# Two row-fetched tiles per turn of 20 groups in place of one per 12, in a message-passing layer

## The chip, the cores and the metric

One core of one Trainium2 chip runs the whole program. The metric is the device time of one execution in microseconds, lower is better: 2063.98 us before the change, the median of three runs (2063.33 to 2064.05).

## The reference

A graph layer over 6250 nodes (256 features: 64 scalars and 64 three-vectors) and 200,000 edges sorted by destination. For each edge the reference takes the projected features of the source node, weights from a small network of the edge's 16 radial features, and sums the products over the edges of each destination:

```python
up0 = h0 @ W_up0
up1 = jnp.einsum('ncx,cd->ndx', h1, W_up1)
r = jax.nn.silu(edge_rbf @ M1)
r = jax.nn.silu(r @ M2)
r = jax.nn.silu(r @ M3)
tpw = (r @ M4).reshape(-1, 4, C)
x0 = up0[snd]
x1 = up1[snd]
m0e = tpw[:, 0] * x0 * sh0[:, None] + tpw[:, 3] * jnp.einsum('ecx,ex->ec', x1, sh1) * inv3
m1e = tpw[:, 1][:, :, None] * x0[:, :, None] * sh1[:, None, :] + tpw[:, 2][:, :, None] * x1 * sh0[:, None, None]
msg0 = jax.ops.segment_sum(m0e, rcv, num_segments=n)
msg1 = jax.ops.segment_sum(m1e, rcv, num_segments=n)
...
return jnp.concatenate([n0, n1.reshape(n, 3 * C)], -1)
```

What is left out is work per node: linear maps of the sums, a polynomial of them, a norm over all nodes, and at last the residual `x + layer` and a layer norm.

## The kernel before, in words

The 200,000 edges are padded to 196 groups of 1024, a group being 8 tiles of 128 edges; 1563 tiles hold edges. Four groups form a round (49 rounds), and each group uses one of four slots of buffers (`SLOTS`). A first stage projects all nodes and writes the rows `up_rows` to DRAM, 1 KB per node. The main stage (`edges_near`) then takes group after group:

- SP loads the group's source indices, spherical parts and radial features (`load_edges`, L228 and L229) as soon as the products of the group four earlier are done.
- POOL gathers the source rows, one indirect DMA per tile into `X[u][:, t, :]` (L551), after a wait for the group's loads and for the products of the group four earlier, which used that slot.
- TensorE and ScalarE run the edge network (L569, L578, L601 and the activations L702); VectorE multiplies the weights with the gathered rows in four banks of two tiles each (`products`, L775 and L779, the fourth bank last) and makes one-hot tiles (L746, L750); TensorE sums the products with these into strips (L622, L625), moves the strips to nodes (L636), and VectorE adds them to the sums (L789).
- From group 104 on, the node work of finished node tiles is put between the steps, one node tile per round. The last two node tiles and the norms over all nodes come behind the last group.

One tile in 12 groups is not gathered by POOL. It is the eighth tile of the last group of a turn (`in_hand`; `TURN` is three rounds). SP reads its 128 row numbers (`hand_idx`, L518) and issues one DMA per row (`fetch_rows`, L535) into a ninth slot `X[3][:, 8, :]`. The rows go out in 11 bundles, one in each of 11 successive steps of SP, one of 8 rows and ten of 12; the last bundle goes out in SP's step two groups behind the tile's own. VectorE waits for the tile ahead of the fourth bank of that group. There are 16 such tiles.

Each engine has its own program, ordered by hand, and waits by semaphores only. `run_steps` writes it out: turn 0, the turn in which node work begins and the last turn are unrolled, and the turns between stand in two loops. Before, turns 0, 8 and 16 are unrolled (the last has four groups), and the loops are turns 1 to 7 and 9 to 15.

Node tiles use buffers `a`, `a_sq`, `vv` and `b` by a number s: s = 0 for those inside the main stage, s = 1 and s = 2 for the last two.

Of the kernel before, what the change touches and what calls it, by code (L numbers as in the profile page):

```python
# [12 lines left out]
P = 128  # L13
C = 64
J = 4
F = J * C
TG = 8
GE = TG * P
SLOTS = 4
# [14 lines left out]
LATE = 2  # L34


TURN = 3
BUNDLES = SLOTS * TURN - 1
WEIGHT_PARTS = (("w_lin", 9 * C), ("w_self", 2 * P), ("w_back", 2 * P), ("w_m1", P), ("w_m2", P), ("w_m3", P),
                ("w_m4", 2 * F), ("poly0", 5), ("poly1", 4), ("affine", 3))  # L40
WEIGHT_COLUMNS = sum(width for _name, width in WEIGHT_PARTS)
# [2 lines left out]
class Shapes:  # L44


    def __init__(self, nodes, edges):
        self.nodes = nodes
        self.edges = edges
        self.tiles = -(-(nodes + REACH) // (2 * P))  # L50
        self.half = self.tiles * P
        self.chunks = -(-self.tiles // CH)
        self.rows = 2 * self.half
        self.groups = SLOTS * (-(-edges // (GE * SLOTS)))
        self.edge_tiles = self.groups * TG
        self.padded_edges = self.groups * GE
        self.full_tiles = -(-edges // P)
        self.dump = self.rows
        self.sum_rows = self.rows + P

        self.rounds = self.groups // SLOTS
        self.early = self.tiles - LATE
        self.hand_tiles = self.rounds // TURN
        self.node_from = self.rounds - self.early


# [49 lines left out]
    engine.sem_inc(passed, 1)  # L116


def bundle(q):

    return P // 4 * q // BUNDLES * 4, P // 4 * (q + 1) // BUNDLES * 4


def run_steps(engine, step, sz, extra):
# [304 lines left out]
def edges_near(nc, block, path, sz, up_dram, hand_in, load_edges, idx, sh, rbf, loaded, parts, lane_row, rel, strip_at, base_i,  # L429
               sums, eps_col, node):  # L430

    G = sz.groups

    def full(g):

        return min(TG, max(0, sz.full_tiles - g * TG)) if isinstance(g, int) else TG

    def tiles_of(g, b):

        return min(2, max(0, full(g) - first_tile(b)))  # L440

    w_m1, w_m2, w_m3, w_m4 = parts["w_m1"], parts["w_m2"], parts["w_m3"], parts["w_m4"]
    with ExitStack() as ctx:
        def sb(name, shape, dt=F32):
            return ctx.enter_context(nc.sbuf_tensor("near_" + name, shape, dt))
# [4 lines left out]
        def sem(name):  # L450
            return ctx.enter_context(nc.semaphore("near_" + name))

        X = [sb(f"X{s}", [P, TG + (s == SLOTS - 1), F]) for s in range(SLOTS)]
        hand_idx = sb("hand_idx", [1, P], I32)
        hid = sb("hid", [P, 4 * P])
        node.b.append(hid[:, :].rearrange("p (j n) -> p j n", j=J))
        hid3 = [sb(f"hid3_{s}", [P, 4 * P]) for s in range(2)]
        prod = [sb(f"prod{s}", [P, TG, 8, C]) for s in range(2)]  # L460
        hot = [sb(f"hot{s}", [P, TG, 4, NEAR]) for s in range(2)]
# [10 lines left out]
        late_ps = {sz.early: product_banks[3].rearrange("p (b n) -> p b n", b=2),  # L472
                   sz.early + 1: product_banks[0].rearrange("p (b n) -> p b n", b=2)}
        assert tiles_of(G - 1, 3) == 0

        for buffers, last in ((node.a, node.a[0]), (node.a_sq, node.a_sq[0]), (node.vv, node.vv[0]),
                              (node.b, hid3[G % 2][:, :].rearrange("p (j n) -> p j n", j=J))):
# [18 lines left out]
        gathers_cleared, loads_cleared, fetches_cleared = (  # L496
            sem(f"{name}_cleared") for name in ("gathers", "loads", "fetches"))
        cells_cleared = sem("cells_cleared")
        hand_idx_in, by_hand = sem("hand_idx_in"), [sem(f"by_hand{s}") for s in range(2)]

        n_in = 2
        hand_rows = [sum(bundle(q)[1] - bundle(q)[0] for q in range(s, BUNDLES, 2)) for s in range(2)]

        def in_hand(u, m, r):

            return r == TURN - 1 and u == SLOTS - 1 and not (isinstance(m, int) and m >= sz.hand_tiles)

        @block.sync
        def _(sp):
            def step(i, u, k, m, r):  # L510
                g = SLOTS * i + u
                if not (isinstance(g, int) and g < SLOTS):
                    at_least(sp, prod_done, BANKS * (g - SLOTS + 1))
                    clear(sp, loads_cleared)
                    load_edges(sp, g, u)
                phase = SLOTS * r + u
                if phase == 2 and not (isinstance(m, int) and m >= sz.hand_tiles):
                    sp.dma_start(hand_idx[:, :], hand_in[bass.ds(m, 1), :]).then_inc(hand_idx_in, 16)  # L518
                if phase >= SLOTS - 1 and not (isinstance(m, int) and m >= sz.hand_tiles):
                    fetch_rows(m, phase - SLOTS + 1)  # L520
                if phase < 2 and not (isinstance(m, int) and m < 1):
                    fetch_rows(m - 1, BUNDLES - 2 + phase)

            def fetch_rows(n, q):


                if q == 0:
                    sp.wait_ge(hand_idx_in, 16 * (n + 1))
                    clear(sp, fetches_cleared)
                begin, end = bundle(q)  # L530
                _loads, rows = nc.values_load_multi_w_load_instructions(
                    hand_idx[0:1, begin:end], engines=(mybir.EngineType.SP,), min_val=0, max_val=sz.rows - 1,
                    skip_runtime_bounds_check_because="sources are rows of x, as for the gathers")
                for p, row in zip(range(begin, end), rows):
                    sp.dma_start(X[SLOTS - 1][p:p + 1, TG, :],  # L535
                                 up_dram[bass.ds(row, 1), :]).then_inc(by_hand[q % 2], 16)

            with path.fast(sp):
                path.begin(sp)
                run_steps(sp, step, sz, 0)  # L540
                sp.wait_ge(added, G)
# [198 lines left out]
        def _(dve):  # L740
# [20 lines left out]
            def products(g, i, u, m, r, b):  # L761
                n = tiles_of(g, b)
                if n == 0:
                    return
                t = from_t = slice(first_tile(b), first_tile(b) + n)
                if b == 0:
                    turn = TG * TURN - (u == SLOTS - 1)
                    dve.wait_ge(gathered[u], 16 * (turn * m + TG * r + full(g) - in_hand(u, m, r)))
                    at_least(dve, summed, g - 1)
                if b == BANKS - 1 and in_hand(u, m, r):  # L770
                    from_t = slice(TG - 2, TG + 1, 2)
                    for s in range(2):
                        dve.wait_ge(by_hand[s], 16 * hand_rows[s] * (m + 1))
                dve.wait_ge(mm4, BANKS * g + sum(tiles_of(g, q) > 0 for q in range(b + 1)))
                nc.vector.tensor_tensor(prod[u % 2][:, t, 0::7, :], tpw_ps[b][:, 0:n, 0::3, :],  # L775
                                        X[u][:, from_t, 0:C].unsqueeze(2).to_broadcast([P, n, 2, C]), ALU.mult)
                x1 = X[u][:, from_t, C:F].rearrange("p t (k c) -> p t k c", k=3)
                for v in range(2):
                    done = nc.vector.tensor_tensor(prod[u % 2][:, t, 1 + 3 * v:4 + 3 * v, :],  # L779
                                                   tpw_ps[b][:, 0:n, 1 + v:2 + v, :].to_broadcast([P, n, 3, C]),  # L780
                                                   x1, ALU.mult)
                done.then_inc(prod_done, 1)
# [528 lines left out]
class NodeWork:  # L1311
# [3 lines left out]
    def __init__(self, nc, ctx, sz, x, sums, parts, fold_halves):  # L1315
        def sb(name, shape):
            return ctx.enter_context(nc.sbuf_tensor("node_" + name, shape, F32))

        def sem(name):
            return ctx.enter_context(nc.semaphore("node_" + name))  # L1320

        self.nc, self.sums = nc, sums
        self.x = x
        self.w_lin = parts["w_lin"].rearrange("p (v c) -> p v c", v=3)
        self.w_self, self.w_back = (parts[name].rearrange("p (v c) -> p v c", v=2) for name in ("w_self", "w_back"))
        self.poly0, self.poly1 = parts["poly0"], parts["poly1"]
        self.a = [sb(f"a{s}", [P, J, P]) for s in range(2)]
        self.a_sq = [sb(f"a_sq{s}", [P, 3, P]) for s in range(2)]
        self.vv = [sb(f"vv{s}", [P, P]) for s in range(2)]
        self.b = [sb("b0", [P, J, P])]  # L1330


        self.moments = sb("moments", [P, 4, sz.tiles])
        self.centre = sb("centre", [P, 1])
        self.fold_halves = fold_halves
        self.unused = sb("unused", [P, 1])
        self.whole, rest = divmod(sz.nodes, 2 * P)
        self.rest = [min(max(rest - h * P, 0), P) for h in range(2)]
        self.a_done, self.a_out, self.sq_done = sem("a_done"), sem("a_out"), sem("sq_done")
        self.poly_step, self.acc_done, self.b_done = sem("poly_step"), sem("acc_done"), sem("b_done")  # L1340
        self.o_done, self.o_out, self.o_squared = sem("o_done"), sem("o_out"), sem("o_squared")
        self.o_vectors, self.cleared = sem("o_vectors"), sem("cleared")
        self.centre_folded, self.centre_made = sem("centre_folded"), sem("centre_made")
# [394 lines left out]
```

## Time and profile before

| what | value |
|---|---|
| median of three runs | 2063.98 us (2063.33 to 2064.05) |
| the profiled execution | 2059.06 us |
| its span, first to last instruction | 2057.0 us |
| granted TensorE clock, mean | 0.918 |
| gathers of POOL | 1547 |
| rows fetched by SP | 2048 |

The profile is of one execution. Times in it are microseconds from the start of the span. PE is TensorE (PEld its weight loads), DVE is VectorE, ACT is ScalarE, POOL is GpSimd, SP the sync engine; a q behind a name is an engine's sequencer, which issues transfers and waits. "issue" is time in which an engine waited for nothing that the profile shows. A busy time of an engine is a sum over the whole span; whether the engine sets the end is told by the chain of waits, not by its share.

### The profile page before, as it was taken

To read this page: it belongs to the slowest core of one execution; us is meant where nothing else is said; L and a number is where in the kernel's file an instruction comes from. 1 tells how busy PE (TensorE), PEld (TensorE's weight loads), DVE (VectorE), ACT (ScalarE), POOL (GpSimd) and SP (SyncE) were. 2 spreads that over 40 slices of the span, in tenths; PEclk is the share of its full clock that TensorE was granted. 3 is DMA by queue.
4 is the path that set the end of the run, shared out by engine and by line. 5 is a ranking of instruction groups with operands and counts; after the bars stand their busy time and mean duration, and the time that the engine had idled before them with its cause. 6 is when DMAs were issued, how large, how long until landed. Compare 5 with 4: busy or idle time off the path is not lost.

```text
span 2057.0 us, 64055 instructions
## 1 busy us (share of the span) xinstructions
PE 1682.9 (82%) x21415; PEld 1050.0 (51%) x21415; DVE 1481.3 (72%) x3588; ACT 548.7 (27%) x1215; POOL 1474.6 (72%) x1556
## 2 busy tenths in 40 slices
PE   5787888788888778887888988888898898888884
PEld 5444444454444445444545555555555555555554
DVE  4666676666767667676667777778687777778777
ACT  3222222122222212222222323223232232322236
POOL 3777777777777777777777777777777777777730
PEclk8889989888898988999989999999899999999998
DMA  8444444444444444444444444444444444444423
GB/s 319 114 116 118 116 117 116 118 117 116 118 117 117 117 117 117 117 117 117 117 116 116 117 117 119 118 117 117 117 118 117 118 117 117 119 116 118 116 60 128
DMA packets 138339, 248.70 MB, mean 121 GB/s; under 512 B 58864, under 2 KB 86400, under 8 KB 137952
## 3 DMA queue, kind: packets, MB, share of 16 engines
q0 software_dynamic: 74256, 202.87, 34.6%
q1 hardware_dynamic: 57088, 34.46, 5.9%
q10 hardware_dynamic: 6608, 6.55, 0.9%
q8 instruction: 201, 3.29, 0.7%
q14 instruction: 186, 1.52, 0.2%
HBM read 230.64 MB, written 13.11 MB: 118 GB/s over the span
## 4 chain that ended last, share of the span: by engine, by line
POOL 53%; issue 21%; PE 9%; DVE 8%; DMA 5%; ACT 2%; DVEq 1%; POOLq 0%; ACTq 0%; SPq 0%
POOL near_X L551 53%; DVE near_prod L779 4%; DMA near_X<-up_rows,edges 4%; PE near_tpw_ps L601 2%; PE near_layers_ps L578 1%; PE near_sum_ps L625 1%; PE near_sum_ps L622 1%; DVE near_prod L775 1%; PE up_ps L408 1%; PE near_layers_ps L569 1%; PE near_sum_ps L636 1%; DMA x<-x_cm_dram 1%; DVEq L785 0%; PE near_layers_ps L1355 0%; PE near_layers_ps L1420 0%
## 5 line engine op out<-in xcount | busy, mean ns | idle before, releaser
L551 POOL DMA_INDIRECT near_X<-up_rows,edges x1547 | 1462.8, 946 | 504.5 <-issue 492.0
L779 DVE TENSOR_TENSOR near_prod<-near_tpw_ps,near_X 128x384 f32<-128x384 f32 x1564 | 791.7, 548 | 0.0
L775 DVE TENSOR_TENSOR near_prod<-near_tpw_ps,near_X 128x256 f32<-128x256 f32 x782 | 327.2, 418 | 446.5 <-DMA near_X<-up_rows,edges 347.8
L702 ACT ACTIVATE near_hid<-near_layers_ps 128x512 f32<-128x512 f32 x588 | 351.1, 597 | 1064.0 <-PE near_layers_ps L578 970.0
L601 PE MATMUL near_tpw_ps<-table,near_hid 64*128 64x256 f32 x3126 | 502.2, 430 | 13.9 <-DVE near_prod L779 13.4
L622 PE MATMUL near_sum_ps<-near_prod,near_hot 128*24 128x256 f32 x3130 | 267.9, 415 | 246.8 <-DVE sums L789 239.0
L601 PEld LDWEIGHTS near_tpw_ps<-table,near_hid 64*128 64x128 f32 x3126 | 300.8, 200 | 157.9 <-issue 77.1
L625 PE MATMUL near_sum_ps<-near_prod,near_hot 128*24 128x128 f32 x9378 | 361.1, 289 | 0.0
L625 PEld LDWEIGHTS near_sum_ps<-near_prod,near_hot 128*24 128x24 f32 x9378 | 296.8, 110 | 80.6 <-issue 19.8
L578 PE MATMUL near_layers_ps<-near_hid,table 64*64 64x256 f32 x3136 | 290.3, 444 | 3.9 <-ACT near_hid L702 3.9
L622 PEld LDWEIGHTS near_sum_ps<-near_prod,near_hot 128*24 128x24 f32 x3130 | 62.6, 103 | 399.6 <-issue 346.1
L569 PE MATMUL near_layers_ps<-rbf,table 32*128 32x256 f32 x784 | 142.3, 440 | 68.3 <-issue 54.2
L750 DVE TENSOR_TENSOR near_hot<-near_mark_ps,edges 128x768 f32<-128x768 f32 x196 | 187.7, 957 | 6.8
L578 PEld LDWEIGHTS near_layers_ps<-near_hid,table 64*64 64x64 f32 x3136 | 88.1, 143 | 124.2 <-issue 124.2
L707 ACT ACTIVATE near_strips<-near_sum_ps 128x256 f32<-128x256 f32 x196 | 75.3, 384 | 277.0 <-PE near_sum_ps L625 258.3
L636 PEld LDWEIGHTS near_sum_ps<-near_shift,near_strips 128*128 128x128 f32 x784 | 105.5, 195 | 69.5 <-ACT near_strips L707 57.7
L636 PE MATMUL near_sum_ps<-near_shift,near_strips 128*128 128x88 f32 x784 | 136.9, 298 | 1.2 <-ACT near_strips L707 1.0
L569 PEld LDWEIGHTS near_layers_ps<-rbf,table 32*128 32x128 f32 x784 | 60.6, 188 | 112.2 <-issue 90.0
L789 DVE TENSOR_TENSOR sums<-near_sum_ps,sums 128x176 f32 x196 | 66.8, 341 | 58.7 <-PE near_sum_ps L636 39.1
L746 DVE TENSOR_TENSOR near_mark_ps<-near_mark_ps,rel 128x192 f32<-128x192 f32 x196 | 70.5, 360 | 17.9 <-PE near_sum_ps L625 17.1
L757 DVE TENSOR_TENSOR near_shift<-near_mark_ps,strip_at 128x88 f32<-128x88 f32 x196 | 47.4, 242 | 0.0
L1355 PE MATMUL near_layers_ps<-sums,table 128*128 (+1 forms) x368 | 47.2, 281 | 0.0
(154 smaller groups left out, 649.3 us busy)
## 6 DMA issues: line engine op xcount, KB each, us to landing
near_X<-up_rows SPq DMA_DIRECT2D x2048, 1.0 KB
near_X<-up_rows,edges POOLq DMA_INDIRECT x1547
rbf<-rbf_in_dram SPq DMA_DIRECT2D x196, 64.0 KB
x<-x_cm_dram SPq DMA_DIRECT2D x12, 512.0 KB, 14.0
up_rows<-up_sb ACTq DMA_DIRECT2D x12, 512.0 KB, 9.7
out_dram<-fin_y SPq DMA_DIRECT2D x12, 512.0 KB, 2.9
edges<-edges_in_dram SPq DMA_DIRECT2D x196, 20.0 KB
table<-table_dram SPq DMA_DIRECT2D x1, 998.0 KB, 9.7
```

The lines of the kernel that those rows point to most:

```text
L551: pool.indirect_dma_start(out=X[u][:, t, :], out_offset=None, in_=up_dram[:, :], in_offset=bass.IndirectOffsetOnAxis(ap=idx[u][:, t:t + 1] ...
L569: nc.tensor.matmul(hid_ps[:, r, :], w_m1[rows, :], rbf[u][32 * r:32 * (r + 1), :], start=True, stop=True).then_inc(mm1, 1)
L578: nc.tensor.matmul(hid_ps[q * C:(q + 1) * C, h, :], weights[rows, rows], hid[rows, q * 2 * P:(q + 1) * 2 * P], start=True, stop=True).then ...
L601: done = nc.tensor.matmul(tpw_ps[2 * r + h][:, k, :, :], hid3[u % 2][rows, q * P:(q + 1) * P], w_m4[rows, h * F:(h + 1) * F], start=True, ...
L622: done = nc.tensor.matmul(strip_ps[rows, :, :], hot[u % 2][:, t, 0, :], prod[u % 2][:, t, 0:4, :], start=k == 0, stop=tiles_of(g, b) == 0)
L625: done = nc.tensor.matmul(strip_ps[rows, 0:c + 1:c, :], hot[u % 2][:, t, c, :], prod[u % 2][:, t, 3 + c:8:4 - c, :], start=False, stop=k = ...
L636: done = nc.tensor.matmul(node_ps[:, b, :], strips[u % 2][:, b * P:(b + 1) * P], shift[u % 2][:, :], start=True, stop=True)
L702: nc.scalar.activation(out[:, :].rearrange("p (r n) -> p r n", r=2), hid_ps, ACT.Silu).then_inc((act1, act2, act3)[layer], 1)
L707: nc.scalar.activation(strips[u % 2][:, :], sum_ps[:, 0:F], ACT.Copy).then_inc(strips_out, 1)
L750: nc.vector.tensor_tensor(hot[u % 2][:, :, :, :], marks.unsqueeze(2).to_broadcast([P, TG, 4, NEAR]), sh[u][:, :, :].unsqueeze(3).to_broadc ...
L775: nc.vector.tensor_tensor(prod[u % 2][:, t, 0::7, :], tpw_ps[b][:, 0:n, 0::3, :], X[u][:, from_t, 0:C].unsqueeze(2).to_broadcast([P, n, 2, ...
L779: done = nc.vector.tensor_tensor(prod[u % 2][:, t, 1 + 3 * v:4 + 3 * v, :], tpw_ps[b][:, 0:n, 1 + v:2 + v, :].to_broadcast([P, n, 3, C]), ...
```

## The change

A turn is now five rounds, 20 groups, and two tiles of a turn are fetched by SP: the eighth tile of groups 9 and 19 of the turn (`HANDS`), except that neither the last group (195) nor any beyond it is taken. Each tile goes out in ten bundles (12, 12, 12, 12, 16, 12, 12, 12, 12 and 16 rows), in ten successive steps of SP that end, as before, two groups behind the tile's own; so every step of SP has a bundle. The first lies in the ninth slot of `X[1]`, the second in that of `X[3]`, each with two semaphores of its own; the row numbers of the next tile are loaded at the end of the step ahead of its first bundle. With five rounds to a turn, turns 0, 5 and 9 are unrolled (the last has 16 groups), and the loops are turns 1 to 4 and 6 to 8. The second set of `a`, `a_sq` and `vv` has no buffers of its own any more; it lies in a product buffer, that of the groups with an even slot number.

```diff
-TURN = 3
-BUNDLES = SLOTS * TURN - 1
+TURN = 5
+HANDS = (9, 19)
+BY_SP = (0, 1)
+BUNDLES = 10
...
+def bundle(q, of):
+
+    return P // 4 * q // of * 4, P // 4 * (q + 1) // of * 4
+
+
+def hand_at(m, phase, groups):
+
+    if phase not in HANDS or (isinstance(m, int) and SLOTS * TURN * m + phase >= groups - 1):
+        return None
+    j = HANDS.index(phase)
+    return j if j in BY_SP or not (isinstance(m, int) and m < 1) else None
...
-        X = [sb(f"X{s}", [P, TG + (s == SLOTS - 1), F]) for s in range(SLOTS)]
+        X = [sb(f"X{s}", [P, TG + (s in [phase % SLOTS for phase in HANDS]), F]) for s in range(SLOTS)]
...
+        spare = prod[G % 2][:, :, :, :].rearrange("p t k c -> p (t k c)")
+        for buffers, late in ((node.a, spare[:, 0:J * P].rearrange("p (j n) -> p j n", j=J)),
+                              (node.a_sq, spare[:, J * P:7 * P].rearrange("p (j n) -> p j n", j=3)),
+                              (node.vv, spare[:, 7 * P:8 * P]),
+                              (node.b, hid[:, :].rearrange("p (j n) -> p j n", j=J))):
+            buffers.append(late)
...
+        def gathers(u, m, r):
+
+            g = SLOTS * (TURN * m + r) + u
+            mine = [phase for phase in HANDS if phase % SLOTS == u]
+            late = sum(HANDS.index(phase) not in BY_SP for phase in mine) if not (isinstance(m, int) and m < 1) else 0
+            here = TG * r + full(g) - sum(phase <= SLOTS * r + u and hand_at(m, phase, G) is not None for phase in mine)
+            return (TG * TURN - len(mine)) * m + (here + late)
...
-                if phase >= SLOTS - 1 and not (isinstance(m, int) and m >= sz.hand_tiles):
-                    fetch_rows(m, phase - SLOTS + 1)
-                if phase < 2 and not (isinstance(m, int) and m < 1):
-                    fetch_rows(m - 1, BUNDLES - 2 + phase)
+                for j in BY_SP:
+                    q = (phase - HANDS[j] + BUNDLES - 3) % (SLOTS * TURN)
...
+                    if q < BUNDLES:
+                        fetch_rows(j, n, q)
+                for j in BY_SP:
+
+                    if (phase + 1 - HANDS[j] + BUNDLES - 3) % (SLOTS * TURN) == 0 and hand_at(m, HANDS[j], G) is not None:
...
                 for p, row in zip(range(begin, end), rows):
-                    sp.dma_start(X[SLOTS - 1][p:p + 1, TG, :],
-                                 up_dram[bass.ds(row, 1), :]).then_inc(by_hand[q % 2], 16)
+                    sp.dma_start(X[HANDS[j] % SLOTS][p:p + 1, TG, :],
+                                 up_dram[bass.ds(row, 1), :]).then_inc(by_hand[j][q % 2], 16)
...
                 if b == BANKS - 1 and in_hand(u, m, r):
                     from_t = slice(TG - 2, TG + 1, 2)
+                    j = hand_at(m, SLOTS * r + u, G)
                     for s in range(2):
-                        dve.wait_ge(by_hand[s], 16 * hand_rows[s] * (m + 1))
+                        dve.wait_ge(by_hand[j][s], 16 * hand_rows(j, s) * (m + (j in BY_SP)))
...
-        self.a = [sb(f"a{s}", [P, J, P]) for s in range(2)]
-        self.a_sq = [sb(f"a_sq{s}", [P, 3, P]) for s in range(2)]
-        self.vv = [sb(f"vv{s}", [P, P]) for s in range(2)]
+        self.a = [sb("a0", [P, J, P])]
+        self.a_sq = [sb("a_sq0", [P, 3, P])]
+        self.vv = [sb("vv0", [P, P])]
```

The row numbers in DRAM now have two lines per turn.

## Rows read from the trace of the kernel before

**Rows 1.** Page, part 1 (busy us, share, instructions) and part 4 (the chain)

```profile
PE 1682.9 (82%) x21415; PEld 1050.0 (51%) x21415; DVE 1481.3 (72%) x3588; ACT 548.7 (27%) x1215; POOL 1474.6 (72%) x1556
...
POOL 53%; issue 21%; PE 9%; DVE 8%; DMA 5%; ACT 2%; DVEq 1%; POOLq 0%; ACTq 0%; SPq 0%
```

**Rows 2.** Page, part 5: busy us, mean ns of one, idle before and what ended it

```profile
L551 POOL DMA_INDIRECT near_X<-up_rows,edges x1547 | 1462.8, 946 | 504.5 <-issue 492.0
...
L775 DVE TENSOR_TENSOR near_prod<-near_tpw_ps,near_X 128x256 f32<-128x256 f32 x782 | 327.2, 418 | 446.5 <-DMA near_X<-up_rows,edges 347.8
```

**Rows 3.** Waits of POOL: us in total, times, longest us

```profile
POOL near_X L551 <- issue: 492.0, 1506, 33.2
POOL near_X L551 <- DVE near_prod L779: 11.6, 38, 0.3
```

**Rows 4.** Timeline of POOL: start us, us, engine, line, what, idle before

```profile
45.78 1.11 POOL L551 DMA_INDIRECT near_X<-up_rows,edges  x1 [33.24 <-issue]
...
1946.39 0.94 POOL L551 DMA_INDIRECT near_X<-up_rows,edges  x1 [0.30 <-issue]
...
1978.88 0.95 POOL L551 DMA_INDIRECT near_X<-up_rows,edges  x1 [0.30 <-issue]
```

**Rows 5.** Chain that ended last, in order of time: start us, us, what

```profile
1965.14 2.70 DMA near_X<-up_rows,edges
...
1967.87 0.04 DVE near_prod L775
```

**Rows 6.** Line 535 alone, SP's row fetches: ns min/median/max, first and last start

```profile
L535 SPq DMA_DIRECT2D near_X<-up_rows x2048: 224/228/296, 47.2 to 1942.6; - x187
```

**Rows 7.** Timeline of SP's transfers, groups 159 to 161

```profile
1599.38 0.35 SPq L228 DMA_DIRECT2D edges<-edges_in_dram  x1
...
1601.62 3.17 SPq L535 DMA_DIRECT2D near_X<-up_rows  x8
...
1614.62 0.36 SPq L228 DMA_DIRECT2D edges<-edges_in_dram  x1
...
1617.05 4.76 SPq L535 DMA_DIRECT2D near_X<-up_rows  x12
...
1624.00 0.36 SPq L228 DMA_DIRECT2D edges<-edges_in_dram  x1
...
1626.43 5.14 SPq L535 DMA_DIRECT2D near_X<-up_rows  x12
```

**Rows 8.** Waits of SP

```profile
SPq L116 <- DVE near_prod L779: 523.1, 171, 17.6
```

**Rows 9.** Timelines of POOL and VectorE, groups 156 and 160

```profile
1590.03 0.95 POOL L551 DMA_INDIRECT near_X<-up_rows,edges  x1 [0.30 <-issue]
...
1598.77 0.95 POOL L551 DMA_INDIRECT near_X<-up_rows,edges  x1 [0.30 <-issue]
...
1607.88 0.42 DVE L775 TENSOR_TENSOR near_prod<-near_tpw_ps,near_X 128x256 f32<-128x256 f32 x1 [1.56 <-PE near_tpw_ps L601]
...
1613.37 1.01 DVE L779 TENSOR_TENSOR near_prod<-near_tpw_ps,near_X 128x384 f32<-128x384 f32 x2
...
1630.04 0.95 POOL L551 DMA_INDIRECT near_X<-up_rows,edges  x1 [0.30 <-issue]
```

**Rows 10.** Timelines of SP and VectorE at the fetched tile of group 35

```profile
394.87 4.81 SPq L535 DMA_DIRECT2D near_X<-up_rows  x12
...
407.60 0.42 DVE L775 TENSOR_TENSOR near_prod<-near_tpw_ps,near_X 128x256 f32<-128x256 f32 x1
```

**Rows 11.** Timeline of TensorE at the turn before group 156

```profile
1603.53 1.22 PE L569 MATMUL near_layers_ps<-rbf,table 32*128 32x256 f32 x4 [3.83 <-issue]
```

**Rows 12.** Waits of TensorE

```profile
PE near_layers_ps L569 <- issue: 54.2, 13, 13.4
```

**Rows 13.** Page, part 3, queues: packets, MB, share of the 16 engines

```profile
q0 software_dynamic: 74256, 202.87, 34.6%
q1 hardware_dynamic: 57088, 34.46, 5.9%
```

More of the change, by code:

```diff
@@ L62, in __init__ @@
         self.early = self.tiles - LATE
-        self.hand_tiles = self.rounds // TURN
         self.node_from = self.rounds - self.early
@@ L116, in clear @@
     engine.sem_inc(passed, 1)
-def bundle(q):
-    return P // 4 * q // BUNDLES * 4, P // 4 * (q + 1) // BUNDLES * 4
+def bundle(q, of):
[5 more added lines that the diff above has]
+    return j if j in BY_SP or not (isinstance(m, int) and m < 1) else None
 def run_steps(engine, step, sz, extra):
@@ L451, in sem @@
             return ctx.enter_context(nc.semaphore("near_" + name))
-        X = [sb(f"X{s}", [P, TG + (s == SLOTS - 1), F]) for s in range(SLOTS)]
+        X = [sb(f"X{s}", [P, TG + (s in [phase % SLOTS for phase in HANDS]), F]) for s in range(SLOTS)]
         hand_idx = sb("hand_idx", [1, P], I32)
         hid = sb("hid", [P, 4 * P])
-        node.b.append(hid[:, :].rearrange("p (j n) -> p j n", j=J))
         hid3 = [sb(f"hid3_{s}", [P, 4 * P]) for s in range(2)]
@@ L498, in edges_near, with hand_rows @@
         cells_cleared = sem("cells_cleared")
-        hand_idx_in, by_hand = sem("hand_idx_in"), [sem(f"by_hand{s}") for s in range(2)]
+        hand_idx_in = sem("hand_idx_in")
+        by_hand = [[sem(f"by_hand{j}_{s}") for s in range(2)] for j in range(len(HANDS))]
         n_in = 2
-        hand_rows = [sum(bundle(q)[1] - bundle(q)[0] for q in range(s, BUNDLES, 2)) for s in range(2)]
+        ACT_BUNDLES = 32
+        def hand_rows(j, s):
+            of = BUNDLES if j in BY_SP else ACT_BUNDLES
+            return sum(bundle(q, of)[1] - bundle(q, of)[0] for q in range(s, of, 2))
         def in_hand(u, m, r):
-            return r == TURN - 1 and u == SLOTS - 1 and not (isinstance(m, int) and m >= sz.hand_tiles)
+            return hand_at(m, SLOTS * r + u, G) is not None
+        def gathers(u, m, r):
[4 more added lines that the diff above has]
+            return (TG * TURN - len(mine)) * m + (here + late)
         @block.sync
@@ L516, in step, with fetch_rows @@
                 phase = SLOTS * r + u
-                if phase == 2 and not (isinstance(m, int) and m >= sz.hand_tiles):
-                    sp.dma_start(hand_idx[:, :], hand_in[bass.ds(m, 1), :]).then_inc(hand_idx_in, 16)
-                if phase >= SLOTS - 1 and not (isinstance(m, int) and m >= sz.hand_tiles):
-                    fetch_rows(m, phase - SLOTS + 1)
-                if phase < 2 and not (isinstance(m, int) and m < 1):
-                    fetch_rows(m - 1, BUNDLES - 2 + phase)
-            def fetch_rows(n, q):
+                for j in BY_SP:
+                    q = (phase - HANDS[j] + BUNDLES - 3) % (SLOTS * TURN)
+                    n = m if phase <= HANDS[j] + 2 else m + 1
+                    if HANDS[j] + 2 >= SLOTS * TURN and phase <= HANDS[j] + 2 - SLOTS * TURN:
+                        n = m - 1
+                    elif HANDS[j] + 2 >= SLOTS * TURN:
+                        n = m
+                    if isinstance(n, int) and (n < 0 or hand_at(n, HANDS[j], G) is None):
+                        continue
+                    if q < BUNDLES:
+                        fetch_rows(j, n, q)
+                for j in BY_SP:
+                    if (phase + 1 - HANDS[j] + BUNDLES - 3) % (SLOTS * TURN) == 0 and hand_at(m, HANDS[j], G) is not None:
+                        sp.dma_start(hand_idx[:, :],
+                                     hand_in[bass.ds(m * len(HANDS) + j, 1), :]).then_inc(hand_idx_in, 16)
+            def fetch_rows(j, n, q):
                 if q == 0:
-                    sp.wait_ge(hand_idx_in, 16 * (n + 1))
+                    sp.wait_ge(hand_idx_in, 16 * (len(BY_SP) * n + j + 1))
                     clear(sp, fetches_cleared)
-                begin, end = bundle(q)
+                begin, end = bundle(q, BUNDLES)
                 _loads, rows = nc.values_load_multi_w_load_instructions(
@@ L766, in products @@
                 if b == 0:
-                    turn = TG * TURN - (u == SLOTS - 1)
-                    dve.wait_ge(gathered[u], 16 * (turn * m + TG * r + full(g) - in_hand(u, m, r)))
+                    dve.wait_ge(gathered[u], 16 * gathers(u, m, r))
                     at_least(dve, summed, g - 1)
@@ L1719 @@
             sh_p.transpose(0, 2, 1, 3).reshape(sz.groups * P, TG * 4)], axis=1),
-        "hand_in": src_p[TURN * SLOTS - 1::TURN * SLOTS, TG - 1, :],
+        "hand_in": np.stack([src_p[min(turn + phase, sz.groups - 1), TG - 1, :]
+                             for turn in range(0, sz.groups, SLOTS * TURN) for phase in HANDS]),
         "dst_pt": dst_p.transpose(2, 0, 1).reshape(P, sz.edge_tiles),
```

## The prediction

> **What bounds the kernel now.** I read the page first: its busy shares and its chain. TensorE is busy 82% of the span, VectorE and GpSimd (POOL) 72% each, so the shares alone would point at TensorE; but the chain that ended last lies on POOL for 53% of the span, and another 21% is "issue", time in which nothing was waited for [rows 1]. The groups of instructions say what POOL does: 1547 indirect gathers (L551) at 946 ns each, and beside them VectorE's first product of a group (L775), which waited 347.8 us in total for just those gathers to land [rows 2]. Then the waits of POOL alone: its idle time is 492.0 us of "issue" in 1506 pieces, the one long piece (33.2 us) being the start; the 38 pieces put down to VectorE are 0.3 us at most, the same gap as everywhere [rows 3]. So POOL never waits for anybody. The timeline confirms it by arithmetic: the first gather starts at 45.78, the last of the 1547 at 1978.88, hence (1978.88 - 45.78) / 1546 = 1.2504 us from one to the next [rows 4], of which 0.95 are work and 0.30 the gap. Last, the chain in order of time at the end: the last gather of group 193, issued at 1965.14, lands 2.70 us later, VectorE's first product starts at 1967.87, and everything up to 2057.0 hangs on that [rows 5]. The kernel is a start of 45.8 us, a metronome of gathers, and an end of about 91.9 us (2057.0 - 1965.14) behind the last gather of group 193.
>
> **The change, part by part.** *Gathers removed.* There are 1563 edge tiles; 16 of them SP fetches row by row now (one per 12 groups), which leaves 1547. By the new rule groups 9 and 19 of each turn of 20 are taken unless the group is 195 or beyond: phase 9 in turns 0 to 9 (the last is group 189), phase 19 in turns 0 to 8, 19 tiles in all. So 3 gathers go, 1544 stay. All 19 lie before group 193, as did the 16, so the gathers up to the anchor of the end fall by 3 as well: 3 x 1.2504 = 3.75 us less.
>
> *What the extra rows cost POOL.* SP fetches 19 x 128 = 2432 rows in place of 2048, 1.575 per gather in place of 1.324, 19% more. What a row in flight does to the pace can be bounded from below by nothing (a gather moves at 946 ns whatever SP does) and from above by the stretch without rows: SP's last row is issued at 1942.6, and from 1946.39 to 1978.88 there are 26 intervals [rows 4, 6], 1.2496 us each, 0.8 ns under the mean. Put down wholly to the rows, 19% of 0.8 ns over 1544 gathers is 0.23 us. I take 0.05, nearer to nothing, because 0.8 ns is far inside the few ns by which single gathers differ.
>
> *SP.* A step on SP waits until the group four earlier is multiplied, loads the edges and radial features of its group, reads row numbers into registers and issues the rows. From the first load to the last row, 8 rows take 1599.38 to 1604.79 = 5.41 us; 12 rows take 7.19 us (from 1614.62) or 7.57 (from 1624.00) [rows 7]. So a row costs 0.45 to 0.54 us. The new bundles are eight of 12 rows and two of 16 per tile (before: one of 8 and ten of 12), and 16 rows come to 9.0 to 9.7 us. Per turn of 20 that is 16 steps of 12 and 4 of 16, a mean of 7.6 to 8.0 us, while POOL needs 7.9 x 1.2504 = 9.88 us per group. SP now waits 523.1 us in total for VectorE [rows 8]; that is the cover of the longer steps, and it gets thinner. Queued behind a long bundle are the next group's loads. POOL needs these: in the tightest place, group 160, its first gather starts at 1630.04, while SP turned to the loads at 1614.62 [rows 7, 9], so a lateness of 2 us from a longer bundle disappears in 15 less a landing. The load of row numbers, now twice per turn, sits one step ahead of its use (0.3 us of SP).
>
> *The deadline of a fetched tile.* The last bundle goes out in the step two groups behind its tile, before and after, and VectorE asks for it ahead of its fourth bank. In the tightest of the 16, group 35, the last row was issued by 394.87 + 4.81 = 399.68 and the fourth bank started at 407.60 [rows 10]: 7.92 us. The landing of a single row has no row of its own; by the nearest, the 2.70 us of a whole gather [rows 5], 5.2 us are spare. The last bundle is now of 16 rows, 1.8 to 2.2 us longer, so some 3 us stay. Behind that wait on VectorE stand the fourth bank's products, the next one-hot tiles and the next group; even late by a few us they would cost nothing, as VectorE lags and recovers every turn (next point).
>
> *Fewer turns.* Engines in loop form jump back at the end of a turn. TensorE shows it: 3.83 us of "issue" ahead of layer 1 at 1603.53, and 54.2 us in 13 such pieces, (54.2 - 13.4) / 12 = 3.4 us for each of 12 jumps [rows 11, 12]. The loops now run turns 1 to 4 and 6 to 8: 5 jumps in place of 12, 24 us of TensorE's waiting gone. I cost it at nothing: after that jump VectorE started group 156 at 1607.88, 9.11 us behind the group's last gather at 1598.77 (at the end it is 2.73), yet POOL went on in step, with a gap of 0.30 at its own turn's first gather at 1590.03 [rows 5, 9]. POOL needs the buffers of the group four earlier, and the tightest such slack is again group 160: group 156 is multiplied at 1613.37 + 1.01 = 1614.38, the gather starts at 1630.04, 15.7 us [rows 9]. A waiting that doesn't reach POOL is repaid within a few groups.
>
> *Buffers moved.* The second set of node buffers now lies in a product buffer and is written by the node tile after the last looped one, once the strips of group 194 are copied; ScalarE stood behind that copy before as well. Nothing is added to the path. X1 and X3 get a ninth slot each; no instruction is added by that.
>
> *Sum.* Span 2057.0 - 3.75 + 0.05 = 2053.3 us. The profiled execution took 2059.06 in all, so 2055.4 for its like; the median of the runs shown is 2063.98, 4.9 us above the profiled one, and I carry the difference over: 2063.98 - 3.7 = 2060.3 us, or 0.18% less. A measurement of this kernel tells some 0.2% (4.13 us) from no change, so this forecast stands just inside no change.
>
> **The rivals.** *The jumps were on the path.* Then 7 x 3.4 = 24 us go beside the gathers: 2036. For it: TensorE is the busiest engine, and the stalls are long. Against it: the constant pace of POOL [rows 3, 4]. The Trainium skill (Runtime: NRT & Kernel Launch, Instruction fetch mechanics) says that prefetch is sequential, that a taken jump out of the window forces a fetch before execution goes on, and that kernels therefore prefer full unrolling; the trace agrees for TensorE (3.4 us a jump) and shows no such stall on POOL.
>
> *VectorE ends behind.* The end is anchored where VectorE has caught up. If the new place of the turns left it as far behind as after a jump, 9.11 - 2.73 = 6.4 us are added: 2066.7, still within 0.2%. Against it: the last jump is at group 160, and from 180 on the steps are written out.
>
> *The pace suffers.* 2.4 ns more per gather eats the gain (3.75 / 1544) and gives 2064; the bound of 0.23 us above speaks against it. For it: 19% more rows on the same DMA engines. One sentence from a page: the Trainium skill (DMA: Bandwidth & Descriptors, Issuing engines are not separate DMA queues) states that transfers from SP and POOL run on the same 16 engines and interleave; the trace agrees in so far as the queues share them (34.6% for the gathers, 5.9% for SP's) [rows 13], and the gathers' own duration doesn't show it.
>
> *SP becomes the bound, and the kernel slower.* If SP's step came to more than 9.88 us in the mean, VectorE would wait for its tile every ten groups and the loads would come late, and POOL with them once 15 us of slack are gone. Outside its rows a step costs 7.19 - 12 x 0.45 = 1.8 us, so the point is (9.88 - 1.8) / 12.8 = 0.63 us per row. At 0.70 it would be 10.8 us per group, 196 x 0.9 = 170 us slower, 2230. For it: bundles of 16 rows at up to 9.7 us, and no group is left without rows, where one in 12 was. Against it: rows have cost 0.45 to 0.54 throughout.
>
> **How the numbers follow.** The forecast has 0.81, the jumps 0.04, VectorE's end 0.05, the pace 0.06, SP 0.04. The forecast's own range is that of the runs before (2063.33 to 2064.05, 0.7 us) for each of two medians, so 1.4 us either way: 2058.9 to 2061.7. The range goes on to 2063.2 for most of the pace's case; left out are the jumps, SP, VectorE's end and a part of the tails. Faster by over 0.2% needs 0.4 us more than forecast, well inside that spread: three tenths of 0.81, and the jumps, 0.28. Slower: SP and a little of VectorE's end, 0.05. The rest, 0.67, is no change.
>
> **What would show it.** POOL's group with 1544 gathers, 946 ns, no wait above 0.3 us, and a last gather near 1975.1: the main step. A pace of 1.2504 us, or else the rows cost something. SP's 16-row steps at 9.0 to 9.7 us; no wait of VectorE's fourth bank for SP's rows. TensorE's waits ahead of layer 1 down to some 30 us in all, with the time not following. The stretch from the last gather of group 193 to the end at 91.9 us within 0.5; if the end is longer with the gathers in place, the lag of VectorE was mis-sized. The forecast is wrong if POOL shows waits for loads or products, or the pace moves by over 1 ns.

## The result and the profile after

| what | before | after |
|---|---|---|
| median of 13 runs on one chip | 2063.33 us | 2059.02 us |
| ratio, 95% interval | | 0.9979 (0.9972 to 0.9987) |
| the same comparison on a second chip | 2059.22 us | 2055.11 us, 0.998 (0.997 to 0.9989) |
| span of the first profile | 2057.0 us | 2053.1 us |
| gathers, rows by SP | 1547, 2048 | 1544, 2432 |

The kernel is 4.3 us faster by the medians, 4.1 on the second chip. The gain is 0.21% with an interval of 0.13 to 0.28: it is clear of zero, and the interval spans the 0.2% that the prediction took as its line between no change and faster. The 3.7 us that were forecast (0.18%) are inside the interval on either chip. The two profiled executions took 2059.06 and 2054.88 us, some 4 us less than the medians of 13, so spans are compared with spans here and medians with medians.

The page after, parts 1, 4 and 5, answers [rows 1, 2]:

```profile
PE 1677.4 (82%) x21415; PEld 1049.5 (51%) x21415; DVE 1477.6 (72%) x3588; ACT 548.7 (27%) x1215; POOL 1471.3 (72%) x1553
...
POOL 59%; issue 21%; DVE 7%; PE 6%; DMA 4%; ACT 1%; DVEq 1%; POOLq 0%; ACTq 0%; SPq 0%
...
L590 POOL DMA_INDIRECT near_X<-up_rows,edges x1544 | 1459.5, 945 | 503.4 <-issue 493.4
...
L814 DVE TENSOR_TENSOR near_prod<-near_tpw_ps,near_X 128x256 f32<-128x256 f32 x782 | 324.9, 415 | 485.4 <-DMA near_X<-up_rows,edges 396.2
```

Nothing but the count has moved on POOL: 1544 gathers of 945 ns. VectorE waits longer for gathers than before (396.2 us against 347.8), which would fit a VectorE that is less often behind; that is not shown. The timeline of POOL, its first and its last gather, beside [rows 4]:

```profile
45.78 1.11 POOL L590 DMA_INDIRECT near_X<-up_rows,edges  x1 [33.25 <-issue]
...
1974.56 0.95 POOL L590 DMA_INDIRECT near_X<-up_rows,edges  x1 [0.30 <-issue]
```

And the chain in order of time, beside [rows 5], where the end is anchored:

```profile
1960.82 2.81 DMA near_X<-up_rows,edges
```

So the span comes apart as the prediction built it. The start is the same 45.78. The pace is (1974.56 - 45.78) / 1543 = 1.2500 us. The end, from the last gather of group 193, is 2053.13 - 1960.82 = 92.3 us against 91.9. The 3.88 us of the two spans are 3 x 1.2504 = 3.75 for the gathers, 1543 x 0.37 ns = 0.57 for the shorter pace, less 0.44 for the end. Which of the last two belong to the change is the first question for the experiments. The second is whether what the prediction set at nothing (rows in flight, jumps, a later tile, SP's longer steps) is nothing. Theory: the time is start + gathers x pace + end, and all else is hidden while POOL never waits. Rivals: rows stretch the pace; the jumps back were on the path and 7 fewer of them are part of the gain; SP sets the pace once its steps fill a group.

The experiments ran on three further chips. The kernel before has a median of 2059.22 us on the one with "after again", "no tiles, 20 groups", two per 16 and three per 20; of 2059.19 on the one with "before again", no rows, the later step and "no tiles, 4 groups"; and of 2058.66 on the one with turns of 12 and 8 groups. Each ratio is to the kernel before on the same chip:

| kernel | gathers | rows | jumps | median us | ratio |
|---|---|---|---|---|---|
| after again | 1544 | 2432 | 5 | 2055.11 | 0.998 |
| before again (one run) | 1547 | 2048 | 12 | 2058.78 | |
| no rows | 1544 | 0 | 5 | 2054.83 | 0.998 |
| tiles one step later | 1544 | 2432 | 5 | 2055.18 | 0.998 |
| no tiles, 20 groups | 1563 | 0 | 5 | 2078.71 | 1.0094 |
| no tiles, 12 groups | 1563 | 0 | 12 | 2078.41 | 1.0094 |
| no tiles, 8 groups | 1563 | 0 | 20 | 2078.47 | 1.0099 |
| no tiles, 4 groups | 1563 | 0 | 44 | 2079.86 | 1.0098 |
| two tiles per 16 | 1539 | 3072 | 8 | 2049.53 | 0.995 |
| three tiles per 20 | 1534 | 3712 | 5 | 2403.98 | 1.1672 |

### The profile page after: what moved, and what is told of

Read it like the earlier page. It is cut to its first block, busy times and chain, and to the rows that moved or that the text cites. A ratio compares the mean times of both kernels' runs of the same rounds, so it can differ in the third digit from the quotient of the medians.

```text
span 2053.1 us, 64414 instructions
## 1 busy us (share of the span) xinstructions
PE 1677.4 (82%) x21415; PEld 1049.5 (51%) x21415; DVE 1477.6 (72%) x3588; ACT 548.7 (27%) x1215; POOL 1471.3 (72%) x1553
## 4 chain that ended last, share of the span: by engine, by line
POOL 59%; issue 21%; DVE 7%; PE 6%; DMA 4%; ACT 1%; DVEq 1%; POOLq 0%; ACTq 0%; SPq 0%
POOL near_X L590 59%; DVE near_prod L818 3%; DMA near_X<-up_rows,edges 3%; PE near_tpw_ps L640 2%; PE near_sum_ps L664 1%; PE near_layers_ps L617 1%; PE near_sum_ps L661 1%; DVE near_prod L814 1%; PE up_ps L417 1%; DMA x<-x_cm_dram 1%; PE near_layers_ps L608 0%; DVE fin_bn L1677 0%; PE near_sum_ps L675 0%; ACTq L319 0%; DVE fin_z L1665 0%
## 5 line engine op out<-in xcount | busy, mean ns | idle before, releaser
L814 DVE TENSOR_TENSOR near_prod<-near_tpw_ps,near_X 128x256 f32<-128x256 f32 x782 | 324.9, 415 | 485.4 <-DMA near_X<-up_rows,edges 396.2
L640 PE MATMUL near_tpw_ps<-table,near_hid 64*128 64x256 f32 x3126 | 495.4, 425 | 9.3 <-DVE near_prod L818 9.0
L664 PE MATMUL near_sum_ps<-near_prod,near_hot 128*24 128x128 f32 x9378 | 367.7, 292 | 0.0
L664 PEld LDWEIGHTS near_sum_ps<-near_prod,near_hot 128*24 128x24 f32 x9378 | 303.0, 111 | 80.9 <-issue 21.4
L661 PEld LDWEIGHTS near_sum_ps<-near_prod,near_hot 128*24 128x24 f32 x3130 | 63.4, 104 | 422.7 <-issue 323.7
L608 PE MATMUL near_layers_ps<-rbf,table 32*128 32x256 f32 x784 | 139.4, 432 | 47.3 <-issue 30.6
L1394 PEld LDWEIGHTS near_layers_ps<-sums,table 128*128 128x128 f32 x368 | 42.8, 191 | 7.6 <-issue 5.0
```

The costliest lines, as they stand in the source:

```text
L608: nc.tensor.matmul(hid_ps[:, r, :], w_m1[rows, :], rbf[u][32 * r:32 * (r + 1), :], start=True, stop=True).then_inc(mm1, 1)
L640: done = nc.tensor.matmul(tpw_ps[2 * r + h][:, k, :, :], hid3[u % 2][rows, q * P:(q + 1) * P], w_m4[rows, h * F:(h + 1) * F], start=True, ...
L661: done = nc.tensor.matmul(strip_ps[rows, :, :], hot[u % 2][:, t, 0, :], prod[u % 2][:, t, 0:4, :], start=k == 0, stop=tiles_of(g, b) == 0)
L664: done = nc.tensor.matmul(strip_ps[rows, 0:c + 1:c, :], hot[u % 2][:, t, c, :], prod[u % 2][:, t, 3 + c:8:4 - c, :], start=False, stop=k = ...
L1394: done = nc.tensor.matmul(bank[:, j // 2, j % 2 * P:(j % 2 + 1) * P], self.w_lin[:, (0, 1, 2, 1)[j], C - h * C:C - h * C + P], self.sums[: ...
```

## The experiments

**Both kernels once more, for what one profile differs from the next.** No edit.

> The changed kernel once more, for what one profile differs from the next. Pace theory (time = start + gathers x pace + end): 1544 gathers, span near 2053, median near 2059.0. If the 0.37 ns by which the pace was shorter in its first profile (1250.02 against 1250.39 ns) belongs to the change, it comes again within 0.1 ns; if it is what one execution differs from another, the pace moves by some tenths of a ns.

> The kernel before once more, for its trace. Pace theory: 1547 gathers, first to last 1546 x 1.2500 to 1.2504 = 1932.5 to 1933.2 us, as the repeat of the changed kernel has put its own pace at 1250.43 ns where its first profile had 1250.02. If the change shortened the pace, this one stays at 1250.4 or above.

Measured: the changed kernel has its first and last gather at 45.84 and 1975.25 in this profile, a pace of 1250.43 ns, and an end of 91.2 us. The kernel before has 45.87 and 1978.64, 1250.18 ns, and 91.8 us. The shorter pace of the first profile did not come again; it went the other way. A profile thus fixes the pace to some 0.4 ns (0.6 us over the run) and the end to about 1 us, and of the 3.88 us between the first two spans only the 3.75 for three gathers are the change's.

**No tile by SP.** The slope over a larger dose.

```diff
-HANDS = (9, 19)
-BY_SP = (0, 1)
+HANDS = ()
+BY_SP = ()
...
```

> The changed kernel with no tile fetched by SP: POOL gathers all 1563 tiles, there are no row transfers, and the turn of 20 groups stays (5 jumps back). Pace theory: 19 gathers more than the changed kernel, 19 x 1.2502 = 23.8 us, so 2082.8 (and 20.0 above the kernel before, whose 12 jumps then cost nothing). Theory that rows in flight stretch the pace (up to 0.8 ns at 1.32 rows per gather): 1.2 us less, 2081.6. Theory that the jumps of 12-group turns were on the path at 3.4 us each: 24 us less than the pace theory gives from the kernel before, 2059.

Measured 2078.71 us: 23.6 above the changed kernel where 23.8 were expected, and 19.5 above the kernel before where 20.0 were. The page's row:

```profile
L590 POOL DMA_INDIRECT near_X<-up_rows,edges x1563 | 1477.8, 946 | 509.5 <-issue 466.4
```

One gather costs 23.6 / 19 = 1.24 us of the whole time, its full pace: nothing of a removed gather is lost and nothing comes on top that could be seen. (The interval of the ratio, 1.0077 to 1.011, is 3.4 us either way, some 0.2 us per gather.) This kernel jumps as seldom as the changed one, yet it is slower than the kernel before by the price of 16 gathers; the 24 us that seven jumps would bring are not there.

**The rows taken out.** This tells the rows' share in the pace from the gathers' count.

```diff
-                for p, row in zip(range(begin, end), rows):
+                for p, row in ():
...
-                    from_t = slice(TG - 2, TG + 1, 2)
-                    j = hand_at(m, SLOTS * r + u, G)
-                    for s in range(2):
-                        dve.wait_ge(by_hand[j][s], 16 * hand_rows(j, s) * (m + (j in BY_SP)))
+                    from_t = slice(TG - 2, TG)
```

> The changed kernel without the row transfers: POOL still leaves out 19 tiles, SP reads the row numbers and issues nothing, and VectorE uses in the place of the fetched tile what an earlier group left in the eighth slot (19 tiles of the sums are computed from other rows). 1544 gathers. Pace theory: 2059 on the first chip, 4.1 us below the kernel before on any, with a pace of 1250.0 to 1250.4 ns. Theory that rows in flight stretch the pace: up to 0.8 x 1.54 = 1.2 us less than that.

Measured 2054.83 us against 2055.11 with the rows; the intervals of the two ratios are the same, 0.997 to 0.9989. The page's row shows the same gathers:

```profile
L590 POOL DMA_INDIRECT near_X<-up_rows,edges x1544 | 1459.8, 945 | 503.2 <-issue 458.4
```

The pace is 1250.08 ns here. Over all profiles with a free POOL, it is 1249.90 to 1250.14 in the five kernels without rows and 1250.02 to 1250.43 in the six profiles with rows, up to the 2.0 rows per gather of two tiles per 16. The means differ by 0.2 ns, 0.35 us over a run. Either set spreads as much or more (0.24 and 0.41 ns), but the kernels with rows lie on the upper side, so a price of a few tenths of a microsecond for all rows together is neither shown nor ruled out; 19% more of them would cost less than 0.1 us of it.

**Jumps.** First with a turn of 4 groups, then, as that dose did not act, with turns of 12 and 8; no tile is fetched in any.

```diff
-TURN = 5
+TURN = 1
```

> No tile fetched by SP and a turn of one round, 4 groups: 1563 gathers as in the kernel without fetched tiles, but 43 jumps back in place of 5. Theory that jumps are hidden behind the pace: the same time as that kernel within 1 us, 19.5 us above the kernel before, with TensorE's waits ahead of layer 1 up by 38 x 3.4 = 130 us. Theory that jumps are on the path: 130 us more. Between them: VectorE is 6 to 8 us behind after a jump and gets back some 1.1 us per group in the second half, 4.4 in a turn of 4 groups, so its lag could pile up past the 15.7 us of slack and let POOL wait, some tens of us.

> No tile fetched by SP and the turn of three rounds of the kernel before: 1563 gathers, 12 jumps back over 12 groups. Turns of one round have turned out to jump without any stall on TensorE, so they told nothing; these jumps are the kernel before's own, 3.4 us each. Theory that the stalls are hidden behind POOL's pace: the ratio to the kernel before is that of the turn of 20 groups without fetched tiles, 1.0094, that is 19.5 to 20.0 us above it, with TensorE's waits ahead of layer 1 near 54 us. Theory that they are on the path: 7 x 3.4 = 24 us more than that, 43 us above the kernel before.

> The same with a turn of two rounds: 1563 gathers, 20 jumps back over 8 groups. If the stall stands at this length of loop too: 20 x 3.4 us of waits ahead of layer 1, and by the pace theory the same time, 19.5 to 20.0 us above the kernel before; on the path 15 x 3.4 = 51 us more than the turn of 20 groups. If a loop of 8 groups jumps without a stall, as one of 4 does, the waits stay near the 13 us of the start.

TensorE's waits ahead of layer 1 with turns of 20, 12, 8 and 4 groups, in this order, one kernel each:

```profile
PE near_layers_ps L608 <- issue: 29.5, 6, 12.7
```

```profile
PE near_layers_ps L608 <- issue: 51.1, 13, 11.3
```

```profile
PE near_layers_ps L608 <- issue: 81.8, 21, 13.4
```

```profile
PE near_layers_ps L608 <- issue: 13.2, 1, 13.2
```

The last one was a miss as an experiment: a loop of 4 groups jumps 44 times without a single stall (its count is 44, not the 43 expected of it), so it told nothing of the price of stalls. The other three are a clean dose, beside [rows 12]: one piece at the start and then one for each jump, 5, 12 and 20, at 3.3 to 3.4 us. The time did not follow: 2078.71, 2078.41 and 2078.47, which is 1.0094, 1.0094 and 1.0099 of the kernel before on the same chip, each known to 0.0017 (3.4 us). POOL's last gather came at 1998.90, 1998.39 and 1998.05 in their traces. So 52 us more of waiting on the busiest engine cost 1 us at the most as the ratios stand, which their intervals don't tell from nothing. The waits of POOL in the kernel with 20 jumps say why:

```profile
POOL near_X L590 <- issue: 466.0, 1530, 0.3
POOL near_X L590 <- DMA up_rows<-up_sb: 33.2, 1, 33.2
```

The second row belongs to the start; after it no piece is above 0.3 us.

**Each tile one step later.** The last bundle goes out three groups behind the tile's own step.

```diff
-                    q = (phase - HANDS[j] + BUNDLES - 3) % (SLOTS * TURN)
+                    q = (phase - HANDS[j] + BUNDLES - 4) % (SLOTS * TURN)
...
-                    if (phase + 1 - HANDS[j] + BUNDLES - 3) % (SLOTS * TURN) == 0 and hand_at(m, HANDS[j], G) is not None:
+                    if (phase + 1 - HANDS[j] + BUNDLES - 4) % (SLOTS * TURN) == 0 and hand_at(m, HANDS[j], G) is not None:
```

> The changed kernel with each tile's bundles one step of SP later: the last one goes out three groups behind the tile's own step, when VectorE has just finished the group before the tile's. By the trace of the changed kernel 6.4 to 9.8 us were spare from the last row's issue to the fourth bank, and a step is 9.9 us, so with a landing of 1 to 2.7 us VectorE waits some 1 to 6 us for each of 19 tiles. Pace theory: POOL has 15 us of slack, so the time stays that of the changed kernel within 1 us (the last fetched tile, group 189, lies four groups ahead of the end's anchor). Theory that a late tile is paid: 19 x 1 to 6, so 20 to 110 us more.

Measured 2055.18 us against 2055.11. The delay is real, as the waits of VectorE in this kernel show; in the changed kernel the second row does not occur:

```profile
DVE near_prod L814 <- DMA near_X<-up_rows,edges: 303.2, 131, 5.4
...
DVE near_prod L814 <- DMA near_X<-up_rows: 50.2, 14, 5.1
```

SP's last bundle and VectorE's fourth bank at group 139 in the timelines:

```profile
1430.70 6.75 SPq L574 DMA_DIRECT2D near_X<-up_rows  x16
...
1439.19 0.42 DVE L814 TENSOR_TENSOR near_prod<-near_tpw_ps,near_X 128x256 f32<-128x256 f32 x1 [4.95 <-DMA near_X<-up_rows]
```

VectorE stands still for 4.95 us until the rows that SP had issued by 1437.45 are there, 1.7 us after the last issue (1.1 to 1.9 us over the 19 tiles of this trace). 50 us of such waits cost nothing, since POOL's slack (15.0 us at the least in this trace) takes them up. So a late tile is free up to a point, and "VectorE waits for rows" in a profile is no loss by itself.

**SP filled, and overfilled.** Two tiles per 16 groups give every step 16 rows; three per 20 give 19.2 rows per group.

```diff
-TURN = 5
-HANDS = (9, 19)
+TURN = 4
+HANDS = (7, 15)
...
-BUNDLES = 10
+BUNDLES = 8
...
-                    sp.dma_start(X[HANDS[j] % SLOTS][p:p + 1, TG, :],
+                    sp.dma_start(X[HANDS[j] % SLOTS][p:p + 1, TG + j, :],
...
-                    from_t = slice(TG - 2, TG + 1, 2)
                     j = hand_at(m, SLOTS * r + u, G)
+                    from_t = slice(TG - 2, TG + j + 1, 2 + j)
```

> Two tiles per turn of 16 groups in 8 bundles of 16 rows each: 24 tiles, 1539 gathers, every step of SP with 16 rows. Pace theory: 5 gathers fewer than the changed kernel, 6.25 us, so 2052.8. SP-bound theory: a step of 16 rows takes 9.3 us in the changed kernel's trace, and two waits for row numbers of some 2 us come on top in 16 steps, 9.6 us per group against POOL's 7.875 x 1.2502 = 9.85, so SP just holds; if a step came to 9.95 in the mean, VectorE would be 20 us late at the end, 2073.

```diff
-HANDS = (9, 19)
-BY_SP = (0, 1)
-BUNDLES = 10
+HANDS = (6, 12, 18)
+BY_SP = (0, 1, 2)
+BUNDLES = 6
```

> Three tiles per turn of 20 groups in 6 bundles of 20 or 24 rows: 29 tiles, 1534 gathers. Pace theory alone: 10 gathers fewer than the changed kernel, 12.5 us, so 2046.5. SP-bound theory: 9.3 us plus 5.33 rows x 0.49 = 11.9 us for each of 18 steps and some 9 us for the two others and the waits for row numbers, 223 us per turn against POOL's 157 x 1.2502 = 196.3, so some 27 us per turn and 9.8 turns, 2310; POOL then shows waits for loads or products, for the first time.

Two per 16 took 2049.53 us, 0.995 (0.9933 to 0.9966) of the kernel before and 5.6 us below the changed one where 6.25 were expected. It beats both. The 0.7 us that are missing are inside the interval; in this profile the first gather starts at 46.52, 0.74 us later than in the changed kernel's first, and the pace is 1250.34 ns. The waits of SP, of POOL and of VectorE in it:

```profile
SPq L117 <- DVE near_prod L818: 16.3, 12, 4.7
```

```profile
POOL near_X L590 <- issue: 483.2, 1475, 34.0
POOL near_X L590 <- DMA rbf<-rbf_in_dram: 14.0, 46, 0.3
```

```profile
DVE near_prod L814 <- DMA near_X<-up_rows: 29.3, 11, 5.1
```

SP waits for VectorE only 16.3 us in all (before the change 523.1 [rows 8], after it 355.9): a step of 16 rows takes 9.30 us in the mean and it has 9.85. POOL's first gather of a group now follows the loads in 46 of its gaps, but these are still the usual 0.3 us; the smallest distance from the issue of the loads to that gather fell from 16.0 us in the changed kernel's first profile to 7.9. VectorE waits 29.3 us for rows, and as with the later tiles this is not paid.

Three per 20 took 2403.98 us, where 2310 were expected of the SP-bound theory and 2046.5 of the count alone. The waits of POOL:

```profile
POOL near_X L590 <- issue: 454.6, 1370, 33.4
POOL near_X L590 <- DMA rbf<-rbf_in_dram: 320.4, 123, 4.9
POOL near_X L590 <- DVE near_prod L818: 79.2, 41, 4.3
```

The waits of VectorE for SP's rows, and of SP for VectorE:

```profile
DVE near_prod L814 <- DMA near_X<-up_rows: 310.4, 21, 19.3
```

```profile
SPq L117 <- DVE near_prod L818: 108.6, 24, 13.8
```

SP's transfers, the same step of two successive turns and two of the bundles between:

```profile
1217.83 0.36 SPq L237 DMA_DIRECT2D edges<-edges_in_dram  x1
...
1251.80 10.06 SPq L574 DMA_DIRECT2D near_X<-up_rows  x24
...
1264.73 8.11 SPq L574 DMA_DIRECT2D near_X<-up_rows  x20
...
1442.44 0.36 SPq L237 DMA_DIRECT2D edges<-edges_in_dram  x1
```

Now POOL waits up to 4.9 us at a time, and for SP's loads above all. Over the whole run a turn is 20 x (2315.95 - 45.94) / 195 = 232.8 us long (from the first and the last gather); the one shown, 224.6 us, is the shortest counted from this step. The 223 us worked out are SP's own steps and its waits for row numbers. What they left out is the other side of the same coupling: VectorE waits up to 19.3 us for a late tile, and SP in turn up to 13.8 us for VectorE, since its steps are tied to finished groups. These waits of SP are 108.6 us over 9.75 turns, 11.1 per turn, which brings the 223 to 234. TensorE's mean granted clock is lower in this run too (0.838 of full speed against 0.921); no run separates what that adds.

## Why the prediction held, and where it did not

**The main step held.** Three gathers at the pace of POOL are 3.75 us; the last gather came at 1974.56 and 1975.25 in two profiles where 1975.1 was named. The slope over 19 gathers (1.24 us) and over the 8 from the kernel before to two tiles per 16 (9.69 / 8 = 1.21) confirms that a gather costs its pace and no more. Over the 5 from the changed kernel it is 5.6 / 5 = 1.12, within the noise of so small a step.

**SP's steps held.** A 16-row bundle with its loads, from the timeline of SP after, at the tile of group 119, the tightest, and the fourth bank there, beside [rows 10]:

```profile
1221.14 0.36 SPq L237 DMA_DIRECT2D edges<-edges_in_dram  x1
...
1223.81 6.77 SPq L574 DMA_DIRECT2D near_X<-up_rows  x16
```

```profile
1237.02 0.41 DVE L814 TENSOR_TENSOR near_prod<-near_tpw_ps,near_X 128x256 f32<-128x256 f32 x1
```

From 1221.14 to 1230.58 are 9.4 us; 9.0 to 9.7 were named, and the 38 such steps of this trace have a mean of 9.29, with one above 9.7 (10.07). From the last issue to the fourth bank are 6.4 us, where 7.92 less 1.8 to 2.2 made 5.7 to 6.1. With the 1.7 us of landing that the kernel with later tiles shows, 4.7 are spare, not the 3 that a whole gather's 2.70 us left.

**The jumps held.** Named were some 30 us of TensorE's waits with the time not following; the trace after has 30.6 us in 6 pieces, and the dose from 5 to 20 jumps shows that they are not paid.

**The moved buffers** were not undone by themselves. What they could lengthen is the end, and it measured 92.3 and 91.2 us in the two profiles after against 91.9 and 91.8 before, which is within the 1 us by which profiles of one kernel differ.

**What missed.** The term for the extra rows, 0.05 us, took a stretch without rows (1.2496 us) as an upper bound for the rows' price, 0.8 ns. Kernels without any row run at 1249.90 to 1250.14 ns from the first gather to the last, and over their last 26 intervals anywhere from 1248.3 to 1250.9, so that stretch was chance, and the bound should have been the spread between profiles. It cost nothing in the sum.

The end was named at 91.9 us within 0.5. The first profile has 92.3, the second 91.2, which is outside: the two profiles of one kernel differ by more than the band allowed.

The chances were drawn up around a line of 0.2%, with 0.67 for no change and 0.28 for faster. The median, 0.21%, is just on the less likely side; the interval spans the line, so the result doesn't tell which of the two it was.

The level was off as much as the difference. 2060.3 rests on the median of three runs, 2063.98; with 13 runs the kernel before has 2063.33 on that chip, and the same 3.7 us give 2059.6. The measured 2059.02 lies just above the low end named, 2058.9; of the distance of 1.3 us from the forecast, half is this level and half a difference of 4.3 in place of 3.7, which the interval doesn't tell apart.

**The rivals.** The point from which SP decides, 9.88 us per step, stands: steps of 9.30 in the mean hold, steps of 11.2 (20 rows) and 13.1 (24 rows) do not, and nothing between was tried. Its price was mis-sized wherever it was worked out from SP's steps alone, since late tiles hold SP back as well: 36.5 us per turn (232.8 - 196.3) in place of the 27 expected of three tiles per 20. VectorE's lag at the end did not come (its first product of group 193 follows the last gather by 2.8 us, as before).

## What to carry to other kernels

Where one queue goes like a clock and never waits, count its instructions: the time follows the count at exactly its pace, and waits of busier engines, even tens of microseconds of them, are free while the queue's slack takes them up. Before moving work to another queue, put its fullest step beside the pace of the clock: here 9.3 us of 9.85 still paid (5.6 us of 6.25, within the noise), and 11 to 13 of 9.8 cost a sixth of the run. A gain of three instructions needs the spread between profiles (0.4 ns of pace, 1 us of end) before a few tenths of a microsecond are explained.

## What the runs showed of the hardware

TensorE's jump back costs 3.3 to 3.4 us in the mean in loops of 8, 12 and 20 groups, and in a loop of 4 it shows no wait. With 2 x 21415 matmuls and weight loads over 196 groups that is an estimated 870 instructions in a loop that goes back without a stall and 1750 in one that stalls. The Trainium skill (Runtime: NRT & Kernel Launch, Instruction fetch mechanics) describes an instruction memory that is filled in order ahead of execution, where a taken jump stalls when its target is not in the current window of two pages. The traces agree in kind: 13.2 us of waits in one piece at the start for the loop of 870, 81.8 us in 21 pieces for that of 1750. That instruction fetch is what TensorE waits for is not shown by any run.

POOL's gather of 128 rows of 1 KB keeps 945 to 946 ns and a gap of 0.30 us whether none or two rows per gather go out on SP beside it, in every profile in which it was not made to wait.
